# A two-layer graph network: 79 count tiles made in the first layer and loaded in the second

**Profiler page.** One profiled execution on the slowest core, in us unless ns is written; L12 is line 12 of the kernel. 1 busy time (PEld: TensorE's weight loads), 2 busy tenths in 40 slices (PEclk: granted clock), 3 DMA queues, 4 the chain that ended last, 5 costly groups with the idle time before them and its releaser, 6 DMA issues. The chain is left out here.

```text
span 5672.3 us, 77979 instructions
## 1 busy us (share of the span) xinstructions
PE 3874.2 (68%) x27143; PEld 2832.3 (50%) x27143; DVE 2750.7 (48%) x5342; ACT 2073.5 (37%) x3073; POOL 3997.2 (70%) x4016
## 2 busy tenths in 40 slices
PE   5456666666666656666666666666675989989888
PEld 4334444443444434334444443444453888888873
DVE  5445555545454545454555555555557434434331
ACT  1133333333333343334333333333333333334332
POOL 3777777777777777777777777777732777777750
PEclk9567777777787787877778777778775999999995
DMA  3122222222222222222222222222212444444431
GB/s 94 49 72 83 80 78 82 79 81 81 81 81 79 80 81 80 81 80 80 81 80 81 80 80 81 80 81 80 81 43 72 143 183 157 167 176 159 176 122 31
DMA packets 324626, 529.74 MB, mean 93 GB/s; under 512 B 153682, under 2 KB 204114, under 8 KB 317586
## 3 DMA queue, kind: packets, MB, share of 16 engines
q1 hardware_dynamic: 198162, 395.39, 19.4%
q0 software_dynamic: 126080, 129.36, 10.0%
HBM read 352.75 MB, written 171.69 MB: 92 GB/s over the span
## 5 line engine op out<-in xcount | busy, mean ns | idle before, releaser
L736 POOL DMA_INDIRECT gat<-layer_rows,idx x3864 | 3820.1, 989 | 1181.5 <-issue 1175.1
L1057 ACT ACTIVATE node_buffers<-ps 128x800 bf16<-128x800 f32 x768 | 642.8, 837 | 2371.4 <-PE ps L984 2371.4
L781 PE MATMUL ps<-one_hots,edge_buffers 128*128 128x80 f32 x3128 | 602.0, 355 | 1092.4 <-DVE cT L828 1092.2
L1128 DVE TENSOR_TENSOR edge_buffers<-ps,gat 128x512 f32<-128x512 f32 x391 | 270.3, 691 | 1808.7 <-issue 1532.0
L781 PEld LDWEIGHTS ps<-one_hots,edge_buffers 128*128 128x128 f32 x3128 | 541.1, 261 | 1145.9 <-issue 1135.4
L1762 PE MATMUL ps<-edge_buffers,node_buffers 125*128 125x192 bf16 x7600 | 742.5, 252 | 18.2 <-DMA node_buffers<-stored_counts 12.4
L749 PE MATMUL ps<-w1e,edge_buffers 128*128 128x256 f32 x1564 | 633.7, 547 | 107.7 <-DVE edge_buffers L1128 103.7
L1762 PEld LDWEIGHTS ps<-edge_buffers,node_buffers 125*128 125x128 bf16 x7600 | 687.8, 141 | 36.8 <-DMA node_buffers<-stored_counts 15.8
L762 PE MATMUL ps<-edge_buffers,w2d 128*128 128x512 f32 x782 | 501.4, 728 | 0.7 <-ACT node_buffers L772 0.6
L1723 ACT ACTIVATE node_buffers<-ps 125x800 bf16<-125x800 f32 x448 | 371.2, 839 | 316.6 <-PE ps L1783 292.4
L1176 DVE TENSOR_TENSOR node_buffers<-ps,node_buffers 128x1024 bf16<-128x1024 f32 x384 | 469.5, 1223 | 15.2 <-PE ps L984 5.2
(11 more groups left out here) (201 smaller groups left out, 4031.0 us busy)
## 6 DMA issues: line engine op xcount, KB each, us to landing
stored_counts<-node_buffers SPq DMA_DIRECT2D x384, 400.0 KB, 2.4
node_buffers<-stored_counts SPq DMA_DIRECT2D x48, 3200.0 KB
gat<-layer_rows,idx POOLq DMA_INDIRECT x3864
edge_buffers<-in_edge_quads SPq DMA_DIRECT2D x391, 128.0 KB, 2.0
node_buffers<-in_x SPq DMA_DIRECT2D x5, 625.0 KB
layer_rows<-node_buffers SPq DMA_DIRECT2D x25, 125.0 KB
residual_rows<-node_buffers SPq DMA_DIRECT2D x5, 625.0 KB
layer_rows<-node_buffers SPq DMA_DIRECT2D x5, 625.0 KB
```

Of the source, the lines that this page charges most:

```text
L736: pool.indirect_dma_start(out=gat[:, j, c, :], out_offset=None, in_=table[:, :], in_offset=bass.IndirectOffsetOnAxis(ap=idx[:, half, j, c: ...
L781: mm = pe.matmul(to[:, 0:2 * WIN], rows_of[:, 2 * k:2 * k + 2, :].rearrange("p c f -> p (c f)"), oh[:, j, 2 * k:2 * k + 2, :].rearrange("p ...
L1057: a.activation(stage[:, u % STAGES, part * GP * T:(part + 1) * GP * T].rearrange("p (i h k) -> p h i k", h=2, k=T), ps[:, 2:4, 0:4 * T].re ...
```

**Starting point.**

| | us |
|---|---|
| median of 3 runs | 5619.12 (5618.64 to 5668.9) |
| the profiled execution's own time | 5674.2 |
| its span in the profile | 5672.3 |
| start of the second layer's sums in it (first load of stored counts issued) | 4386.83 |
| their end in it (residual rows loaded for the last stage) | 5505.90 |

**Task.**

```python
h = relu(layernorm(x))
z = concat(h[src], edge_attr) @ W1 + b1            # layer 0, per edge
m = silu(silu(layernorm(z)) @ W2 + b2)
agg = segment_sum(m, dst)
x = x + layernorm(silu(concat(agg, h) @ Wu + bu))
h = relu(layernorm(x))
agg = segment_sum(h[src], dst)                     # layer 1
x = x + relu((h + agg) @ M1 + c1) @ M2 + c2
```

**Modification.**

`ctab` grows from 48 to 79 tiles and all of them are made in the first layer, 13 units in 8 steps. Steps with two units interleave them with the layer's work on TensorE and ScalarE; four instead of two one-hot buffers hold the units. The second layer builds nothing: it loads each tile into one of three buffers (the first load starts in the update stage), and each step is one product, one turn of the sums before it and the sums of one edge block. The gathered blocks fall from 92 to 78. The 28 fetches of keys in the update stage go.

```diff
-    STORED, BUILT = 48, 28
-    TILES = STORED + BUILT
+    TILES = 79
     T0 = NT - TILES
-    GB = 92
+    GB = 78
+    RATE = (13, 8)
...
-        low_hot = view([128, 2, GP, 128], bf16)
-        high_hot = view([128, 2, GP, T], bf16)
+        PAIR_SLOTS = 4
+        low_hot = view([128, PAIR_SLOTS, GP, 128], bf16)
+        high_hot = view([128, PAIR_SLOTS, GP, T], bf16)
...
-        cnt = view([128, 2, GW * T], bf16)
+        cnt = [None] + [view([128, GW * T], bf16) for _ in range(2)]
...
-        UNITS = STORED * GPS
-        FETCH, MASK, KEYS_TURN, HOTS, COUNT, STORE = 0, 4, 6, GPS, GPS + 1, GPS + 6
+        UNITS = TILES * GPS
+        FETCH, MASK, KEYS_TURN, HOTS, COUNT, STORE = 0, 4, 6, 8, 9, 13
+        unit_step = [u * RATE[1] // RATE[0] for u in range(UNITS)]
...
                     edges(e, j + EARLY)
-                    u = unit_at(e, j, COUNT)
-                    if u is not None:
+                    units = units_at(e, j, COUNT)
+                    for u in units[0:1]:
                         pairs(u, 0)
                     ...
                         transposes(pe, s, zp[1]).then_inc(g_t, 1)
+                    for u in units[0:1]:
+                        pairs(u, 1)
                     ...
                         back_transposes(pe, (j - BACK) % 2).then_inc(g_bt, 1)
+                    for u in units[1:2]:
+                        pairs(u, 0)
                     ...
                         second_products(pe, s).then_inc(g_m, 1)
-                    if u is not None:
+                    for u in units[1:2]:
                         pairs(u, 1)
...
+                with sp.If(flagged(sp) == 0):
+                    load_counts(sp, 0)
...
-                    for d in range(TILES):
-                        if not is_built[d]:
-
-                            wait(sp, d_sum, d - 1)
-                            sp.dma_start(cnt[:, d % 2, :], ctab[number[d], :, :]).then_inc(d_load[d % 2], 16)
+                    for d in range(1, TILES):
+
+                        wait(sp, d_sum, d - 2)
+                        load_counts(sp, d)
...
                 with pe.If(flagged(pe) == 0):
-                    for d in range(TILES + 1):
-                        slot(d)
+                    for d in range(TILES):
+                        product(d, 0, LEAD)
+                        if d > 0:
+                            turn(d - 1)
+                        product(d, LEAD, T)
+                        if d < GB:
+                            sums(d)
                     turn(TILES - 1)
```

**Forecast.** The prediction took GpSimd's gathers to pace the first layer, and TensorE and GpSimd both to be nearly full in the second; 5619 - 231 + 42 = 5430 us, range 5365 to 5520.

**Effect.** Faster: a run takes 5.1% less time than it did.

| | before | after |
|---|---|---|
| median, us | 5644.01 (5618.64 to 5670.93, 4 runs) | 5358.08 (5355.46 to 5363.42, 4 runs) |
| ratio | | 0.9494, 95% interval 0.9433 to 0.9555 |
| the profiled execution's span, us | 5672.3 | 5356.4 |

The kernel became 5.1% faster. In 18 later runs of the kernel before it took 5607 to 5623 us, so its two low times above (5618.64 and 5619.12) are the usual ones. The two high ones are some 50 us above them. Against 5616 us the gain is 258 us.

A forecast was written before the change was run, and what follows sets the result against it.

The forecast's parts named there:

- The largest term: Second layer's sums: fewer gathered blocks and no tile building cut 1119 us to 888, a gain of 231 us.
- the price of a step in the second layer: Second layer: product 8.7, turn 0.87, sums 1.20 make 10.8 us, taken as 11.2 for late loads and gathers; 79 steps, 885 us.
- The share near 0.85: Second layer: DMA share by proportion from 172 GB/s at 0.47, for some 300 GB/s of loads beside the gathers.
- 31 more key fetches: First layer, on GpSimd: added fetches at 1.25 us each, 39 us; the additional count units hide behind the gathers.
- a need of 1090 us: Second layer before the change: GpSimd nearly full, 92 blocks of 8 gathers at 1.48 us each.
- The slow gathers: Second layer before the change: gathers take 1174 ns instead of 942 while VectorE builds one-hots.
- The start and end of the second layer's sums: Second layer: 3 us of start added to the 885 us of its 79 steps.
- The drain: End of the first layer: about 3 us of tail added.
- The rival: First layer: 241 two-unit steps run 1.2 us over the gathers' 10 us, adding 290 us, to 5720; slower by over 1%: 0.05.

**Why the prediction was right in kind and too small in size.**

The prediction said 5430 us (5365 to 5520) and 189 us of gain; the kernel took 5358 us. The direction and the mechanism held. The largest term, the time saved in the second layer's sums, was put at 231 us and measured 305.

**Main cause.** The second layer's sums went from 1119 to 814 us, since TensorE no longer builds 28 tiles there, GpSimd gathers 78 blocks and not 92, and VectorE's one-hots no longer hold these gathers up. Both engines had to be relieved. With half of the gathers left out the stage of the kernel before fell by 109 us and stopped at 1010, TensorE's need. With only VectorE's one-hots put back into the new kernel the stage was 1095 us again, although TensorE had no more to do; with an operand of these one-hots in PSUM it was 814 us. The 1095 us are for one-hots in runs of two or three pairs. GpSimd's own account gives what they cost in the kernel before: its gathers with the gaps between them went from 1093 us (736 gathers) to 786 us (624), and of these 307 us some 140 are the 112 gathers fewer at 1.25 us, and some 167 the one-hots, an estimate from the mean of a gather, 1180 ns before and 955 after, against 942 ns undisturbed.

**The step that failed** is the price of a step in the second layer: "so I take 11.2 us: 79 x 11.2 = 885 us". It was 10.08 us, and 79 x (11.2 - 10.08) = 88 us is more than the whole miss of 72. Two things were wrong in it. First, it added up lengths of neighbouring groups of matmuls, which overlap at their ends, to 10.8 us. From start to start the product takes 2.16 + 6.24 = 8.4 us and not 8.7, the turn 0.80 and not 0.87, and the sums 0.88 and not 1.20. The 1.20 us was a mean over stretches with a lower clock besides: in the kernel before a block's sums took 2.00 us at a granted clock of 0.50, after TensorE had waited 5.66 us, and 1.04 us at the full clock. This part is some 57 of the 88 us. Then 0.4 us a step, some 32 us, was added because loads and gathers "will land late". After the first block TensorE waited for none, at a DMA share of 0.92 and 353 GB/s. A load may run up to two products ahead and the gathers up to three blocks; how late things may land before it costs anything was not tried. The share near 0.85, read off by proportion for a step of 10.8 us, was close to the 0.92 of the shorter step; that a share below one must cost something was the error.

**Points that held.** The first layer kept the gathers' pace: 31 more key fetches at 1.25 us, predicted 39 us, measured 39.6, while VectorE's share rose by a quarter. GpSimd was nearly what bounded the second layer before the change: predicted a need of 1090 us, and 109 us came back when half of its gathers went. The slow gathers were put down to VectorE's one-hots, and two runs show it: with the one-hots put back a gather took 1425 ns on average, with one operand of each in PSUM 955 ns. The Trainium skill, "SBUF — State Buffer", section "Who interferes with whom", says that a VectorE instruction with two SBUF inputs contends with a GpSimd instruction that reads SBUF, and that one with at most one SBUF input outside the 2-port modes does not. The traces agree: a gather begun beside one-hots with both inputs in SBUF took 5.03 us, and 0.94 us beside those with one in PSUM. In the update stage of the kernel before a fetch took 2.24 us beside an f32 instruction with both inputs in SBUF, and 0.94 us beside one with a single input.

**Small terms.** The start and end of the second layer's sums cost 18 us over the 79 steps, not 3: the first product took 10.0 us at a clock of about 0.7, and the first block's sums waited 11 us for gathers while loads were under way too, at a DMA share of 1.00. The drain, from the last gather of the first layer to the update, grew by 18.5 us, not 3, as count units were still open in it: with all units counted earlier (two in every step, four key buffers) it was 27 us shorter. The update became 9.8 us shorter, which was not forecast and not tested. Together these took back 20 us of the 88.

**The rival** that two-unit steps run over the gathers' 10 us and cost 290 us did not happen. By the formula of the rate it would have concerned 243 steps and not 241. It was closer than it looked: with two units in every step the kernel took 5630 us, 272 more. The cause was not the units. GpSimd waited 4.3 us before nearly every key fetch for a buffer of keys; with four buffers in place of two the same rate took 5333 us.

**The base.** The profile read for the prediction had last products of 166 us at a mean clock of 0.52. That stage is not touched by the change, yet it took 107 us in the profile after. Both a short and a long one came up with either kernel: 108 us in the old kernel with half of its gathers, 159 us in the new one with PSUM one-hots. Starting from the median of 5619 us rather than from the profiled 5674.2 kept this out of the forecast. Why TensorE keeps one clock or the other there stays open.

**What to carry to other kernels.**

Before work is moved between stages, ask for each of them which engine has slack and what the work does to the others, not how much of it there is: here VectorE's one-hots cost the gathers nothing where one operand was in PSUM, and 0.8 to 1.3 us a pair where both were in SBUF. When a loop is made uniform, price a step from start to start of neighbouring instructions at the clock it will have, and don't charge for DMA traffic only because its share is high: with three buffers a share of 0.92 cost nothing here. A work item that rides beside a stream also brings its own fetch, whose buffer can stall the stream: check its distance in steps before the rate is raised.

**What the runs showed of the hardware.**

- GpSimd's gather instruction of 0.94 us, begun during six back-to-back VectorE instructions with both operands in SBUF, ended 0.83 us after the last of them: 5.03 us. It was not let in between two of them. A key fetch begun during the first of two f32 instructions with both inputs in SBUF, which followed each other without a gap, was: it took 2.24 us and ended 0.83 us after the first. What makes the difference stays open.
- The same VectorE work with one operand as f32 in PSUM left the gathers at 955 ns on average while VectorE was busy 539 of 813 us.
- A core's DMA engines carried 353 GB/s at a share of 0.92 for 3.28 MB loads beside 256-byte gathers, with no wait of TensorE for either after the first block.
- After TensorE had waited 5.66 us for gathers in the kernel before, its clock was granted at 0.50, the lower level, and a block's sums took 2.00 us; at 1.00 they took 1.04 us.
- The granted clock of the last stage was mostly 0.50 or mostly 1.00, the lower and the upper of its two levels (1.2 and 2.4 GHz), in executions of nearly the same code: 159 to 166 us against 107 us. In the kernel before it was 0.50 from 5520 us to the end. In the new kernel with PSUM one-hots it was 0.50 from 5265 to 5393, and 1.00 again from 5395 to the end at 5411. The clock before the stage doesn't tell which: it was 0.99 on average over the sums in the new kernel with PSUM one-hots, whose last stage took 159 us, and 0.99 in the new kernel itself, with 107 us.
